# Four of 32 state products per step on GpSimd, and the next step's front one unit earlier

**Profiler page.** How to read it: one execution, slowest core, us unless ns; L and a number is a source line. 1 busy time by engine, 2 the same in 40 slices (tenths; PEclk the granted TensorE clock), 3 DMA queues, 4 the chain that set the end, 5 groups by cost and what they waited for, 6 DMA issues and landing times. The chain is left out here.

```text
span 4106.5 us, 83418 instructions
## 1 busy us (share of the span) xinstructions
PE 3861.9 (94%) x34816; PEld 2797.0 (68%) x34816; DVE 2865.6 (70%) x3017; ACT 1740.1 (42%) x3466; POOL 1153.5 (28%) x547
## 2 busy tenths in 40 slices
PE   8999999999999999999999977898999888699998
PEld 6777877777777777777777764454445543388876
DVE  5667657766766766776676657999999999754433
ACT  2324424433432442443343236776677667322221
POOL 1111011011111101111111105766787678410000
PEclk9999999999999999999999989999999999899999
DMA  4110110011011011001101021220211111220000
GB/s 151 38 42 28 38 52 30 28 50 43 28 38 42 28 40 50 30 28 50 43 28 38 29 99 57 57 57 14 59 57 57 31 41 47 68 79 26 31 21 16
DMA packets 96789, 183.73 MB, mean 45 GB/s; under 512 B 8337, under 2 KB 12817, under 8 KB 96434
## 3 DMA queue, kind: packets, MB, share of 16 engines
q1 hardware_dynamic: 96434, 178.27, 13.7%
HBM read 152.82 MB, written 25.43 MB: 43 GB/s over the span
## 5 line engine op out<-in xcount | busy, mean ns | idle before, releaser
L238 POOL TENSOR_TENSOR c_lo<-c_raw,c_hi 128x2048 fp32r<-128x2048 f32 x64 | 294.9, 4607 | 1973.2 <-DVE c_hi L341 1973.2
L953 POOL TENSOR_TENSOR b_drive<-b_dt_u,b_bc 128x1024 f32<-128x1024 f32 x256 | 599.9, 2357 | 294.1 <-PE b_y L1380 253.7
L429 DVE TENSOR_TENSOR prob_sums<-prob_sums,probs 128x1024 f32<-128x1024 f32 x480 | 566.7, 1222 | 113.8 <-ACT probs L313 113.8
L402 DVE TENSOR_REDUCE max_parts<-scores 128x2 f32<-128x1024 f32 x512 | 601.9, 1218 | 40.5 <-PE scores L563 40.5
L313 ACT ACTIVATE probs<-scores 128x512 f32<-128x512 f32 x1024 | 528.9, 604 | 213.9 <-PE scores L594 213.9
L1380 PE MATMUL b_y<-b_drive,b_ident 128*128 128x512 f32 x1024 | 502.8, 619 | 117.2 <-DVE b_drive L1245 115.8
L1234 DVE TENSOR_TENSOR_SCAN b_decay<-b_decay,b_drive 128x1024 f32<-128x1024 f32 x256 | 585.5, 2287 | 24.0 <-ACT b_decay L1102 23.4
L394 DVE SCALAR_TENSOR_TENSOR k_lo<-scores,bk_sb,k_hi 128x512 fp32r<-128x512 f32 x256 | 192.4, 751 | 564.3 <-ACT k_hi L298 564.3
L298 ACT ACTIVATE k_hi<-scores,bk_sb 128x512 fp32r<-128x512 f32 x256 | 176.3, 689 | 603.2 <-PE scores L515 603.2
L1380 PEld LDWEIGHTS b_y<-b_drive,b_ident 128*128 128x128 f32 x1024 | 187.4, 193 | 354.8 <-DVE b_drive L1245 197.0
L1102 ACT ACTIVATE b_decay<-b_dt,b_a 128x254 f32<-128x254 f32 x1024 | 425.0, 461 | 0.4
(11 more groups left out here) (220 smaller groups left out, 6277.0 us busy)
## 6 DMA issues: line engine op xcount, KB each, us to landing
c_raw<-in_ctx SPq DMA_DIRECT2D x64, 1024.0 KB, 5.2
b_bc<-bc_scratch SPq DMA_DIRECT2D x128, 256.0 KB, 4.4
q_scratch<-v_sb SPq DMA_DIRECT2D x4, 1024.0 KB, 4.3
q_raw<-q_scratch SPq DMA_DIRECT2D x16, 256.0 KB, 5.2
q_raw<-in_x SPq DMA_DIRECT2D x16, 256.0 KB, 3.2
x_scratch<-q_raw SPq DMA_DIRECT2D x16, 256.0 KB, 5.8
attn_scratch<-attn_out_sb SPq DMA_DIRECT2D x16, 256.0 KB, 2.0
b_attn<-attn_scratch SPq DMA_DIRECT2D x8, 512.0 KB, 4.1
```

The costliest lines, as they stand in the source:

```text
L238: pool.tensor_tensor(c_lo[:, slot], c_raw[:], c_hi[:, slot].bitcast(F32), ALU.subtract).then_inc(c_lo_ready, 1)
L402: dve.tensor_reduce(max_parts[:, g, 2 * pair:2 * pair + 2, s], max_banks[:, 2 * pair:2 * pair + 2, :], AX.X, ALU.max).then_inc(max_taken, 1)
L429: dve.tensor_tensor(part, part, probs[:, u % 4], ALU.add).then_inc(summed, 1)
L953: pool.tensor_tensor(drive[:, m % 4], dt_u[:, 2 * p:2 * p + 2, :].unsqueeze(1).to_broadcast([P, SG, 2, T]), bc[:, g, 0].unsqueeze(2).to_br ...
```

**Timings so far.**

| what | value |
|---|---|
| time, median of 3 runs | 4107.68 us (4106.93 to 4107.93) |
| profiled execution: own time, span | 4108.25 us, 4106.5 us |
| state-space steps with scans | about 2513 to 3550 us of the span |
| one step, from one step's unit 16 to the next one's | 133.0 us |
| 2850 to 2900 us, busy: VectorE, TensorE, ScalarE, GpSimd | 46.58, 47.35, 39.50, 38.99 us of 50 |
| 2800 to 2850 us, busy: VectorE, TensorE, ScalarE, GpSimd | 47.84, 44.27, 30.78, 28.09 us of 50 |
| granted TensorE clock in these two windows | 1.00 and 0.97 of full speed |

**Reference program.**

```python
dt = softplus(dt_low @ dt_proj_w.T + dt_proj_b)
deltaA = exp(dt[..., None] * A)
deltaBx = dt[..., None] * Bm[:, :, None, :] * x[..., None]

def step(h, xs):
    dA, dBx, C = xs
    h = dA * h + dBx
    y = einsum('bdn,bn->bd', h, C)
    return (h, y)
```

**Modification.** Units 5, 12, 13 and 19 of every step leave VectorE's product by C out; GpSimd does it, behind the increments of the unit two further on. In these units the scan writes the state over the increments in SBUF, and the decay slot in PSUM is free as soon as the scan has ended. Nearly all pieces of the next step's front move one unit forward on every engine, and ScalarE's second rounding (`round_sum`) moves from the unit of its exponential to the next one.

```diff
-    PE_HEADS, PE_OUT_LAST, PE_TURN, PE_IN_X, PE_X, PE_DT = (0, 2), 4, 7, (9, 10, 11, 13), 19, (21, 23)
-    PE_IN_Z, PE_OUT = (14, 15, 16, 17, 22, 24, 26, 28), (27, 29, 31)
-    POOL_DT_U1, POOL_DT_H1, POOL_DT_U2, POOL_DT_U3, POOL_RSTD, POOL_OUT = 0, 3, 6, 8, 6, 11
-    POOL_LOW = (28, 31)
+    PE_HEADS, PE_OUT_LAST, PE_TURN, PE_IN_X, PE_X, PE_DT = (0, 2), 3, 6, (8, 9, 10, 12), 18, (20, 22)
+    PE_IN_Z, PE_OUT = (13, 14, 15, 16, 23, 24, 26, 28), (27, 29, 31)
+    POOL_DT_U1, POOL_DT_H1, POOL_DT_U2, POOL_DT_U3, POOL_RSTD, POOL_OUT = 0, 3, 6, 8, 5, 11
+    POOL_LOW = (27, 31)
...
-    ACT_LOG1, ACT_SQUARES, ACT_XN, ACT_XN_T, ACT_SCALE, ACT_TAP, ACT_U = 1, 9, 8, 10, 14, (12, 13, 15, 17), 18
-    ACT_Z, ACT_DBC, ACT_ABS, ACT_EXP, ACT_LOG0, ACT_GATE = (19, 20, 27, 31), 22, (24, 26), (25, 27), 28, 4
+    ACT_LOG1, ACT_SQUARES, ACT_XN, ACT_XN_T, ACT_SCALE, ACT_TAP, ACT_U = 1, 8, 7, 9, 13, (11, 12, 14, 16), 17
+    ACT_Z, ACT_DBC, ACT_ABS, ACT_EXP = (18, 19, 26, 31), 21, (23, 25), (24, 26)
+    ACT_ROUND, ACT_LOG0, ACT_GATE = (24, 27), 28, 4
...
-    DVE_SUM, DVE_X1, DVE_CONV = 6, (2, 4), (12, 13, 14, 16)
+    DVE_SUM, DVE_X1, DVE_CONV = 5, (2, 4), (11, 12, 13, 15)
...
+    POOL_C = (5, 12, 13, 19)
+    C_BEHIND = 2
...
+            def c_product(i, m):
+                pool.wait_ge(scanned, i * units + m + 1)
+                pool.tensor_tensor(drive[:, m % 4], drive[:, m % 4],
+                                   bc[:, m % groups, 1].unsqueeze(2).to_broadcast([P, SG, 2, T]), ALU.mult
+                                   ).then_inc(y_part_pool, 1)
...
                     ).then_inc(drive_ready, 1)
+                    if m - C_BEHIND in POOL_C:
+                        c_product(i, m - C_BEHIND)
...
-                    act.wait_ge(y_part, i * units + m + 1)
+                    if not first or m >= 2:
+                        k, n = (i, m - 2) if m >= 2 else (i - 1, units + m - 2)
+                        if n in POOL_C:
+                            act.wait_ge(scanned, k * units + n + 1)
+                        else:
+                            wait_for_c_product(act, k, n)
...
-                    dve.tensor_tensor_scan(decay[:, m % 2], decay[:, m % 2],
-                                           drive[:, m % 4].rearrange("p n c t -> p (n c t)"),
+                    increments = drive[:, m % 4].rearrange("p n c t -> p (n c t)")
+                    state = increments if m in POOL_C else decay[:, m % 2]
+                    dve.tensor_tensor_scan(state, decay[:, m % 2], increments,
                                            0.0, ALU.mult, ALU.add).then_inc(scanned, 1)
...
-                    pe.wait_ge(y_part, i * units + m + 1 + 2)
+                    wait_for_c_product(pe, i, m)
```

More of the change, by code:

```diff
@@ L773, in mamba @@
         scanned = sem("b_scanned")
-        y_part = sem("b_y_part")
+        y_part, y_part_pool = sem("b_y_part"), sem("b_y_part_pool")
         summed = sem("b_summed")
@@ L798, in z_bank, with wait_for_c_product @@
             return 1 if n == 0 else 2
+        on_vector = [m for m in range(units) if m not in POOL_C]
+        def wait_for_c_product(eng, i, m):
+            if m in POOL_C:
+                eng.wait_ge(y_part_pool, i * len(POOL_C) + POOL_C.index(m) + 1)
+            else:
+                eng.wait_ge(y_part, i * len(on_vector) + on_vector.index(m) + 1)
         def run_steps(eng, front, body, finish):
@@ L860, in body @@
                     if not first:
-                        sp.wait_ge(y_part, (i - 1) * units + LAST_PAIR_AT + g + 1 + 2)
+                        wait_for_c_product(sp, i - 1, LAST_PAIR_AT + g)
                     load_bc(i, g)
@@ L870, in body @@
                     for g in range(groups - LATE_GROUPS):
-                        sp.wait_ge(y_part, i * units + LAST_PAIR_AT + g + 1 + 2)
+                        wait_for_c_product(sp, i, LAST_PAIR_AT + g)
                         load_bc(j, g)
@@ L1132, in body @@
                         exp_of_abs(j, ACT_EXP.index(m))
-                        round_sum(j, ACT_EXP.index(m))
+                    if m in ACT_ROUND:
+                        round_sum(j, ACT_ROUND.index(m))
                     if m == ACT_LOG0:
@@ L1149, in _ @@
             chain = Chain(dve, dve_order)
-            dve.sem_inc(y_part, 2)
             dve.sem_inc(y_ready, 1)
@@ L1241, in body @@
                             end_pair(i - 1, 1 - par, pairs - 1)
[L1242 to L1248, removed]
+                    if m not in POOL_C:
+                        dve.wait_ge(scanned, i * units + m + 1)
+                        if p == 0:
+                            dve.wait_ge(bc_loaded[g], i * 32 + 32)
+                        dve.tensor_tensor(drive[:, m % 4],
+                                          decay[:, m % 2].rearrange("p (n c t) -> p n c t", c=2, t=T),
+                                          bc[:, g, 1].unsqueeze(2).to_broadcast([P, SG, 2, T]),
+                                          ALU.mult).then_inc(y_part, 1)
                     if not first and m == DVE_SUM:
```

**Predicted.** VectorE was taken to set the pace in the state-space stage, with scan and product at 2.29 + 1.22 us a unit. The terms: 4107.7 - 39 - 11 - 13 + 25 = 4070 us, range 4054 to 4090 us.

**After the run.** The kernel needs nearly the same time, 0.33% less.

The changed kernel takes 4093.52 us (median of 6 runs, 4093.03 to 4095.46) against 4107.31 us of the kernel before beside it: a ratio of 0.9967, 95% interval 0.9955 to 0.9979. It is faster by 13.8 us, where 38 were forecast, and outside the range.

What follows compares the result with a forecast made beforehand.

Steps and rivals of the forecast that it cites:

- 39 us of products off VectorE: State-space stage, VectorE: 4 products of 1.22 us in each of 8 steps leave its path, saving 39 us.
- 11 us at the gating of unit 16: VectorE's 1.56 us wait for the sum at unit 16 should shrink in seven steps, saving about 11 us.
- 13 us at the decays of units 28 and 29: Waits of 0.63 + 1.84 us for decays shrink in seven steps, 0.6 us of the latter left; about 13 us saved.
- 25 us lost around unit 5: GpSimd's queue around unit 5 makes scan 8 and its sum late: 3.5 us a step, 25 us over seven.
- The way to a slower kernel that the prediction named: Each of 32 handed-over products delays the next scan 2.36 us: 76 us added, about 4144 us; chance of slower 0.06.

**Why the prediction was wrong.**

The change moves four of 32 products by C per step from VectorE, which sets the pace of the state-space stage, to GpSimd, and most of the next step's front (its norm, projections and convolutions) one unit forward. The forecast was 4070 us (4054 to 4090); 4093.5 us were measured, from 4107.3 us. Its terms, one by one:

- **39 us of products off VectorE: right.** VectorE's products fell from 313.0 to 273.8 us, and a scan that writes its states to SBUF costs the same, 2.28 against 2.29 us.
- **11 us at the gating of unit 16: nearly right.** The gating is VectorE's product of every eighth unit, which needs TensorE's sum. Its wait at unit 16, 0.97 to 1.57 us a step and 9.9 us in the seven steps with a front, is gone. With the front moved and no product handed over, the kernel took 4092.0 us against 4109.8 us beside it, and all waits at the gatings fell from 17.8 to 6.3 us. The prediction named the reason as order: the last convolution now runs ahead of that scan. It did not see where the wait had come from. In the kernel before, the sum of unit 15 ran behind a gap of TensorE, at a granted clock of 0.72 (2833 to 2839 us):

```profile
2834.84 3.67 PE L1380 MATMUL b_y<-b_drive,b_ident 128*128 128x512 f32 x4 [2.33 <-DVE b_drive L1245]
```

  At the 1.98 us that such a sum takes at full clock it would have been done at 2836.8 us, an estimate, and the scan ahead of the gating ended only at 2837.0. The price of a gap stood in the trace that the prediction was made from.
- **13 us at the decays of units 28 and 29: too much.** 0.63 and 1.84 us became 1.76 us, not 0.6: about 5 us in seven steps. ScalarE's loads of tables around the logarithm stayed in one unit (timeline of ScalarE after the change, start us and us):

```profile
2878.12 1.28 ACT L1087 ACT_TABLE_LOAD   x1
2879.41 1.06 ACT L1087 ACTIVATE b_attn<-b_attn 128x1024 f32<-128x1024 f32 x1
2880.38 0.16 ACT L1122 COPY b_decay<-b_zeros 128x8 f32<-128x8 f32 x1
2880.54 1.28 ACT L1126 ACT_TABLE_LOAD   x1
```

  Two loads of 1.28 us and the logarithm of 1.06 us stand between two units' decays, and moving one rounding (two operations of 1.06 us) by a unit does not take them away.
- **25 us lost around unit 5: the step that failed.** The prediction saw that GpSimd's in-order work would bring the increments of units 6 and 8 and the sum behind them late, and put 3.5 us a step on it. The traces show 0.66 us at unit 6 (1.82 in the first step), 1.06 us at unit 8 and 3.4 to 4.6 us at the gating of unit 8: 5.8, 7.4 and 28.3 us over the stage, 41.5 us together, of which the kernel before had 1.5 us. What the sum put at nothing, without a reason, is that TensorE comes back from its wait at a lower clock. With that clock held up in six of the seven steps the same three waits came to 27.7 us, close to the 25 of the forecast: the lateness itself was about the right size.

With the measured terms: 4107.3 - 39.2 - 9.9 - 5 + 41.5 - 1.5 = 4093.2 us, against 4093.5 measured.

**The main cause is the lateness of unit 5's product, through TensorE: 40 us lost where 25 were forecast.** GpSimd works in program order. The norm, moved from unit 6 to unit 5, makes it stand still for 4.60 us until VectorE has the moments; then come unit 6's increments, another product and unit 7's increments; the product of unit 5 ends 7.6 us after its scan. TensorE sums the units in the order of its program and stands still for 6.27 us. Then it does two sums at a granted clock of 0.55 of full speed, mostly at the lower level (1.2 GHz), in 6.56 us, where two take 3.70 us at full clock. The gating of unit 8, on VectorE, needs the sum of unit 7 behind them. The prediction followed GpSimd's queue to VectorE's scans and to the late sum, but not to the clock of an engine that is kept waiting.

The runs show each link. With only unit 5's product put back on VectorE, the kernel took 4065.2 us. With only the norm put back at unit 6 and the product still on GpSimd, 4067.4 us. With everything as changed, but six products of no use in TensorE's gap, the two sums took 3.70 us in six of the seven steps and the kernel 4080.7 us: of the loss, 13 to 15 us are the lower clock and the rest is the lateness itself. With the norm at unit 6 and two such products, 4055.6 us, 52.7 us below the kernel before it: no other large loss is left. Neither half of the change is to blame by itself: the front alone gains 18 us, the products alone, at the old places of the front, 25 us (4083.5 us against 4108.3), and both remedied together 53 us, but as combined in the change only 14 us.

The Trainium skill, TensorE: Matmul & The Clock Gate, section "HAM oscillation — how this bites in real kernels", describes a loop in which every wait for data drops the array's clock, so that each piece of work after it begins slowly and the price is paid anew in every round. The trace of the whole change agrees: in all seven steps that carry a front the granted clock behind the gap was 0.55 to 0.68, and the gating of unit 8 waited. Not every shorter wait did the same here: with the norm at unit 6 the sums behind one of six gaps of 2.75 us ran at full clock. GPSIMD Engine Reference of the Trainium skill, section "3.1 Elementwise — side-by-side cycle accounting", gives 1.96 times VectorE's time for an elementwise add on GpSimd; here the product takes 2.35 against 1.22 us, 1.93 times.

The way to a slower kernel that the prediction named, each handed-over product holding up the next scan by 2.36 us, did not come: at units 12, 13 and 19 of the seven steps with a front VectorE waits for nothing new, and the scan behind unit 19 starts 2.20 us after it.

**What to carry to other kernels.**

Work handed from the pacing engine to an idler one costs nothing only where its result is wanted late and its place in that engine's order is free: look at what stands ahead of it in program order, above all waits, and not at the engine's idle total. Then follow the late result one engine further: here VectorE lost the time, but through TensorE, which stood still and came back at a lower clock. Look for that price in the trace before the change: a sum that takes 3.67 us behind a gap, where the same sum takes 1.98 us elsewhere, shows what a new gap can cost. Two moves that each gain alone can meet in one unit; when a combined change brings less than its parts, run each part by itself and look at the unit where they cross.

**What the runs showed of the hardware.**

Products that nobody uses made the kernel faster: 5.3 us of them per step took 13 us off the time of the whole change (4080.7 against 4093.5 us, in different sets of runs), because the sums behind them ran at full clock in six of the seven steps.

The length of a gap does not by itself tell whether the clock falls. With unit 5's product back on VectorE, TensorE stood still for 2.67 us ahead of the sum of unit 6 in steps two to seven, and that sum then took 3.68, 1.98, 1.98, 1.98, 2.52 and 3.63 us; the granted clock was 1.00 in the third step and 0.55 in the second and seventh. With the norm at unit 6 the gap was 2.75 us, and the two sums behind it took 5.40, 6.75, 5.40, 5.11, 3.70 and 5.14 us; the gating behind them waited 1.80, 3.17, 1.81, 1.52, 0 and 1.54 us, and single times of that kernel ran from 4060.7 to 4068.9 us. With the four products on GpSimd and the front at its old place, in one step a sum took 3.18 us behind a gap of only 1.94 us, and in another two sums took 3.70 us, at full clock, behind one of 2.36 us. What tells these gaps apart was not tried.
